# Splitting the constant transfers of an attention-pooling kernel

**Profile.** The page is one execution under the profiler, slowest core; times in us unless marked ns, Lnnn a source line. Parts: engine busy times, 40 slices in busy tenths (PEclk is TensorE's granted clock), DMA queues, the critical chain, the costliest instruction groups (busy, mean ns, idle before and its releaser), DMA issues.

```text
span 163.4 us, 6883 instructions; the slowest of 8 cores (160.3 to 163.4 us)
## 1 busy us (share of the span) xinstructions
PE 146.3 (90%) x2640; PEld 83.8 (51%) x2640; DVE 106.5 (65%) x619; ACT 124.7 (76%) x354; POOL 121.1 (74%) x162
## 2 busy tenths in 40 slices
PE   7749999999999999999999999999999999996020
PEld 3425587545555555555555555555655555542010
DVE  4951002666676967676768686786767676767985
ACT  3155979778988889898989898988888889984000
POOL 0996856959798999989898979899989898603200
PEclk9986988889999999999999999999999999999955
DMA  5999999865667767777676777676777671000000
GB/s 162 230 285 310 323 310 283 254 190 163 186 190 204 199 195 199 192 185 205 187 215 162 194 198 203 191 207 194 206 193 191 164 216 67 4 6 2 0 30 2
DMA packets 10257, 29.00 MB, mean 177 GB/s; under 512 B 1264, under 2 KB 1392, under 8 KB 10224
## 3 DMA queue, kind: packets, MB, share of 16 engines
q1 hardware_dynamic: 10224, 28.56, 61.5%
HBM read 28.42 MB, written 0.13 MB: 175 GB/s over the span
## 4 chain that ended last, share of the span: by engine, by line
PE 83%; DVE 6%; DMA 6%; ACT 1%; SPq 1%; issue 1%; ACTq 0%; DVEq 0%
PE bank L440 42%; PE bank L458 29%; PE bank L473 7%; DMA xs<-in_xT 6%; DVE xs L400 6%; PE bank L490 5%; ACT t L325 1%; SPq L231 1%; ACT bank L311 0%; ACT t L302 0%; DVE part L387 0%; DVE rest L392 0%; SPq L239 0%; SPq L222 0%; DVE masked L379 0%
## 5 line engine op out<-in xcount | busy, mean ns | idle before, releaser
L325 ACT ACTIVATE t<-bank,bias 128x200 f32<-128x200 f32 x256 | 88.6, 429 | 12.9 <-DVE bias L350 5.5
L440 PE MATMUL bank<-xs,wx 128*32 128x200 f32 (+1 forms) x1536 | 85.2, 342 | 3.0 <-DMA xs<-in_xT 2.9
L400 DVE SCALAR_TENSOR_TENSOR xs<-xs,bank 128x200 f32<-128x200 f32 x256 | 74.9, 358 | 16.4 <-PE bank L490 16.4
L440 PEld LDWEIGHTS bank<-xs,wx 128*32 128x32 f32 (+1 forms) x1536 | 54.7, 107 | 41.9 <-issue 27.4
L283 POOL TENSOR_TENSOR wx<-wx_raw,w_xbc 128x320 f32<-128x320 f32 x63 | 56.2, 893 | 7.2 <-PE bank L440 2.6
L458 PE MATMUL bank<-t,w_all 128*9 128x400 f32 (+1 forms) x512 | 58.7, 513 | 0.2 <-ACT t L325 0.2
L273 POOL TENSOR_TENSOR wx_raw<-early_sb 128x320 f32<-128x320 f32 x63 | 45.6, 724 | 3.6 <-DMA early_sb<-in_early 3.6
L302 ACT ACTIVATE t<-bank 128x400 f32<-128x400 f32 x64 | 32.9, 513 | 11.4 <-PE bank L458 11.4
L257 POOL TENSOR_SCALAR part<-rest,later_sb 128x200 bf16<-128x200 f32 x16 | 12.6, 785 | 22.0 <-DVE rest L392 21.9
L400 DVE DVE_READ_ACCUMULATOR xs<-xs,bank 128x1 f32 x256 | 21.3, 83 | 0.0
L458 PEld LDWEIGHTS bank<-t,w_all 128*9 128x9 f32 (+1 forms) x512 | 14.7, 101 | 8.1 <-issue 5.1
(11 more groups left out here) (30 smaller groups left out, 22.9 us busy)
## 6 DMA issues: line engine op xcount, KB each, us to landing
xs<-in_xT SPq DMA_DIRECT2D x64, 400.0 KB, 4.1
valid_i<-in_masks SPq DMA_DIRECT2D x2, 600.0 KB, 7.5
valid_i<-in_masks SPq DMA_DIRECT2D x1, 400.0 KB, 11.4
early_sb<-in_early SPq DMA_DIRECT2D x1, 290.0 KB, 3.3
later_sb<-in_later SPq DMA_DIRECT2D x1, 268.5 KB, 4.8
out<-pooled_sb SPq DMA_DIRECT2D x1, 120.0 KB, 1.7
out<-pooled_sb SPq DMA_DIRECT2D x1, 8.0 KB, 1.4
```

The lines of the kernel that those rows point to most:

```text
L325: last = nc.scalar.activation(t1[:, i % T1BUF, j, :], z1_ps[n][:, m * L:(m + 1) * L], ACT.Tanh, bias=bias1[:, j, i:i + 1], scale=0.5)
L400: nc.vector.scalar_tensor_tensor(x_of(u), x_of(u), 1.0, wide_of(q)[c][:, m * L:(m + 1) * L], ALU.mult, ALU.mult, accum_out=pooled_sb[:, u: ...
L440: last = nc.tensor.matmul(z1_ps[n][at:at + units, m * L:(m + 1) * L], wx[:, i % WBUF, j, h:h + units], x_of(i * CHUNK + j), start=True, st ...
```

**Timings so far.**

| what | value |
|---|---|
| time, median of 3 runs | 165.04 us (164.28 to 165.21) |
| the profiled execution's own time | 165.23 us |
| its span on the slowest core (core 2) | 163.4 us |
| spans of the 8 cores | 160.3 to 163.4 us |
| TensorE matmul busy | 146.3 us, 90% |
| ScalarE busy | 124.7 us, 76% |
| GpSimd busy | 121.1 us, 74% |
| VectorE busy | 106.5 us, 65% |
| HBM read | 28.42 MB |

**Computes.**

```python
q = broadcast(queries)                                     # 2048 x 200 x 128
feats = concatenate([q, x, q - x, q * x], axis=-1)         # 512 features
h = sigmoid(feats @ w1 + b1)                               # 80 units
h = sigmoid(h @ w2 + b2)                                   # 40 units
scores = where(mask != 0, h @ w3 + b3, -2**32 + 1)
return sum(softmax(scores, axis=1) * x, axis=1)            # over the 200 behaviors
```

**Modification.** The queries of the first 16 chunks stay in `early` (388 columns in place of 580, 194 KB). What the second layer needs goes into a new transfer `mid` (240 columns, 120 KB) behind chunk 1. The rest, with the other queries, is `later` (297 columns, 148.5 KB) behind chunk 3. Two blocks of 128 columns that held the same 32 columns four times are kept once. The bias of chunks 16 to 63 is found at step 4, by 24 matmuls into a bank of its own, and four small matmuls for the third layer move there too. The masks follow chunks 5, 10 and 16 in place of 4, 8 and 12.

```diff
-MASK_AFTER = (4, 8, 12)
+MASK_AFTER = (5, 10, 16)
...
+NEAR = 16
+LAST_CONSTANTS_AT = 4
...
-            load_x(0)
-            sp.dma_start(later_sb[:, :], later).then_inc(in_later, 16)
-            for i in range(1, CHUNKS):
+            for i in range(CHUNKS):
                 load_x(i)
+                if i == 1:
+                    sp.dma_start(mid_sb[:, :], mid).then_inc(in_mid, 16)
+                if i == 3:
+                    sp.dma_start(later_sb[:, :], later).then_inc(in_later, 16)
...
# GpSimd
-                q_i = q_all[:, i * CHUNK:(i + 1) * CHUNK]
+                if i == NEAR:
+                    pool.wait_ge(in_later, 16)
+                q_i = q_of(i)
...
# ScalarE
+                if i == NEAR:
+                    act.wait_ge(far_set, CHUNK)
...
# VectorE: at the start
-                nc.vector.tensor_scalar(bias1[:, j, :], z2_ps[:, j * CHUNKS:(j + 1) * CHUNKS], b1_cols[j], 0.5,
+                nc.vector.tensor_scalar(bias1[:, j, 0:NEAR], z2_ps[:, j * NEAR:(j + 1) * NEAR], b1_cols[j], 0.5,
                                         ALU.add, ALU.mult).then_inc(bias1_set, 1)
-            dve.wait_ge(in_later, 16)
+            dve.wait_ge(in_mid, 16)
...
# VectorE: at step 4 (the third layer's constants and user_sel move there as well)
+            def last_constants():
...
+                dve.wait_ge(far_mm, 1)
+                for j in range(CHUNK):
+                    nc.vector.tensor_scalar(bias1[:, j, NEAR:CHUNKS], far_ps[:, j * (CHUNKS - NEAR):(j + 1) * (CHUNKS - NEAR)],
+                                            b1_cols[j], 0.5, ALU.add, ALU.mult).then_inc(far_set, 1)
...
# TensorE
+            def constants_from_later():
+
+                pe.wait_ge(in_later, 16)
+                pe.wait_ge(w2_set, CHUNK)
+                for c in range(TILES):
+                    last = nc.tensor.matmul(const_ps[TILE * c:TILE * (c + 1), 2 * TILE:2 * TILE + 1], shift_w, w3_b3, start=True, stop=True)
+                last.then_inc(shift_mm, 1)
+                first_constants(far_ps, q_far, CHUNKS - NEAR).then_inc(far_mm, 1)
 
             for i in range(STEPS):
                 if i == 0:
                     constants_for_first()
                 if i < CHUNKS:
                     first_layer(i)
-                if i == 0:
+                if i == 1:
                     constants_for_second()
+                if i == LAST_CONSTANTS_AT:
+                    constants_from_later()
```

More of the change, by code:

```diff
@@ L44 @@
 PENALTY = 2.0 ** 96
[L46 to L50, removed]
+NEAR = 16
+Q_NEAR = NEAR * CHUNK
+E_W1 = Q_NEAR
+E_B1 = E_W1 + 4 * H1
+EARLY_COLS = E_B1 + CHUNK
+M_W2 = 0
+M_W2B2 = M_W2 + CHUNK * W2_COLS
+M_ONES = M_W2B2 + H2
+M_SPOT = M_ONES + TILE
+MID_COLS = M_SPOT + CHUNK
+C_Q = 0
+C_PICK = C_Q + USERS - Q_NEAR
 C_USER = C_PICK + 2 * TILE
 C_OFF = C_USER + PART_ROWS
[L53 to L58, removed]
+C_SHIFT = C_OFF + PARTS - 1
+C_W3B3 = C_SHIFT + TILE
 C_W3 = C_W3B3 + 1
 C_END = C_W3 + 2
+LAST_CONSTANTS_AT = 4
 T1BUF = 4
@@ L110, in scores_at, with pooling_program @@
     return g if left == 0 and 0 <= g < GROUPS - 1 else None
-def pooling_program(nc, xT, early, masks, later, outT):
+def pooling_program(nc, xT, early, mid, masks, later, outT):
     fp32, bf16, int32 = mybir.dt.float32, mybir.dt.bfloat16, mybir.dt.int32
@@ L124, in pooling_program @@
         early_sb = sb("early_sb", [128, EARLY_COLS])
-        q_all = early_sb[:, 0:Q_COLS]
-        w1_sb = early_sb[:, Q_COLS:B1_COLS].rearrange("p (c h) -> p c h", h=H1)
+        q_near = early_sb[:, 0:Q_NEAR]
+        w1_sb = early_sb[:, E_W1:E_B1].rearrange("p (c h) -> p c h", h=H1)
+        b1_cols = [early_sb[:, E_B1 + j:E_B1 + j + 1] for j in range(CHUNK)]
+        mid_sb = sb("mid_sb", [128, MID_COLS])
+        w2_rows = mid_sb[:, M_W2:M_W2B2].rearrange("p (j k) -> p j k", j=CHUNK)
+        w2_b2 = mid_sb[:, M_W2B2:M_W2B2 + H2]
+        ones_w = mid_sb[:, M_ONES:M_ONES + TILE]
+        spots = [mid_sb[:, M_SPOT + j:M_SPOT + j + 1] for j in range(CHUNK)]
         later_sb = sb("later_sb", [128, C_END])
+        q_far = later_sb[:, C_Q:C_PICK]
         pick = later_sb[:, C_PICK:C_USER].rearrange("p (m c) -> p m c", m=2)
@@ L130, in pooling_program @@
         taken_off = [later_sb[:, C_OFF + n:C_OFF + n + 1] for n in range(PARTS - 1)]
[L131 to L136, removed]
+        shift_w = later_sb[:, C_SHIFT:C_SHIFT + TILE]
         w3_b3 = later_sb[:, C_W3B3:C_W3B3 + 1]
@@ L169, in pooling_program @@
         z1_ps, z2_ps, wide_ps, score_ps = bank[0:2], bank[2], bank[3:7], bank[7][:, 0:L]
-        const_ps = bank[4]
+        const_ps, far_ps = bank[4], bank[5]
         def z2_of(couple, m):
@@ L178, in pooling_program @@
         e = bank[7][:, L:2 * L]
-        in_early, in_later = sem("in_early"), sem("in_later")
+        in_early, in_mid, in_later = sem("in_early"), sem("in_mid"), sem("in_later")
         in_mask = [sem(f"in_mask{p}") for p in range(len(MASK_PIECES))]
@@ L188, in pooling_program @@
         bias1_set = sem("bias1_set")
+        far_mm = sem("far_mm")
+        far_set = sem("far_set")
+        shift_mm = sem("shift_mm")
         const_mm = sem("const_mm")
@@ L218, in x_of, with q_of @@
             return xs[:, (u // CHUNK) % XBUF, u % CHUNK, :]
+        def q_of(i):
+            if i < NEAR:
+                return q_near[:, i * CHUNK:(i + 1) * CHUNK]
+            return q_far[:, (i - NEAR) * CHUNK:(i - NEAR + 1) * CHUNK]
         @block.sync
@@ L340, in _ @@
             nc.vector.memset(const_ps[:, 0:3 * TILE], 0.0).then_inc(zeroed, 1)
+            nc.vector.memset(far_ps[:, 0:CHUNK * (CHUNKS - NEAR)], 0.0).then_inc(zeroed, 1)
             dve.wait_ge(in_early, 16)
@@ L345, in _ @@
             for u in range(CHUNK):
-                nc.vector.scalar_tensor_tensor(wx[:, 0, u, :], w1_sb[:, 3, :], q_all[:, u:u + 1], w_xbc[:, :],
+                nc.vector.scalar_tensor_tensor(wx[:, 0, u, :], w1_sb[:, 3, :], q_near[:, u:u + 1], w_xbc[:, :],
                                                ALU.mult, ALU.add).then_inc(wx_first, 1)
@@ L356, in _ @@
                                                ALU.mult, ALU.add).then_inc(w2_set, 1)
[L357 to L363, removed]
+            def last_constants():
+                dve.wait_ge(in_later, 16)
+                dve.wait_ge(shift_mm, 1)
+                nc.vector.tensor_tensor(w3_shifted[:, :], const_ps[:, 2 * TILE:2 * TILE + 1], w3_rest, ALU.add).then_inc(w3_shift_set, 1)
+                dve.wait_ge(w3_shift_set, 1)
+                nc.vector.tensor_scalar(w3_pick[:, 0, :], pick[:, 0, :], w3_main, None, ALU.mult).then_inc(w3_set, 1)
+                nc.vector.tensor_scalar(w3_pick[:, 1, :], pick[:, 1, :], w3_shifted[:, :], None, ALU.mult).then_inc(w3_set, 1)
+                nc.vector.tensor_copy(user_sel[:, :, :],
+                                      user_rows.rearrange("p (u a) -> p u a", a=1).broadcast_to([128, PART_ROWS, 128])
+                                      ).then_inc(user_sel_set, 1)
+                dve.wait_ge(far_mm, 1)
+                for j in range(CHUNK):
+                    nc.vector.tensor_scalar(bias1[:, j, NEAR:CHUNKS], far_ps[:, j * (CHUNKS - NEAR):(j + 1) * (CHUNKS - NEAR)],
+                                            b1_cols[j], 0.5, ALU.add, ALU.mult).then_inc(far_set, 1)
             def set_penalty(p):
@@ L404, in _ @@
             for i in range(STEPS):
+                if i == LAST_CONSTANTS_AT:
+                    last_constants()
                 if i in MASK_AT_STEP:
@@ L423, in _ @@
             pe.wait_ge(in_early, 16)
-            pe.wait_ge(zeroed, 4)
+            pe.wait_ge(zeroed, 5)
             def first_layer(i):
@@ L482, in widen @@
                     pe.wait_ge(user_sel_set, 1)
-                    pe.wait_ge(w3_shift_set, 1)
+                    pe.wait_ge(far_set, CHUNK)
                 elif q < BURSTS - 1:
@@ L492, in widen, with first_constants @@
                 last.then_inc(wide_mm, 1)
-            def constants_for_first():
-                pe.wait_ge(w1_mixed, 2)
+            def first_constants(out, q, n):
                 for j in range(CHUNK):
@@ L499, in constants_for_first @@
                         at = TILE * tile_of(j, p)
-                        last = nc.tensor.matmul(z2_ps[at:at + units, j * CHUNKS:(j + 1) * CHUNKS], w_qac[:, h:h + units],
-                                                q_all.rearrange("p (i j) -> p j i", j=CHUNK)[:, j, :], start=True, stop=True)
-                last.then_inc(bias1_mm, 1)
-            def constants_for_second():
+                        last = nc.tensor.matmul(out[at:at + units, j * n:(j + 1) * n], w_qac[:, h:h + units],
+                                                q.rearrange("p (i j) -> p j i", j=CHUNK)[:, j, :], start=True, stop=True)
+                return last
+            def constants_for_first():
+                pe.wait_ge(w1_mixed, 2)
+                first_constants(z2_ps, q_near, NEAR).then_inc(bias1_mm, 1)
+            def constants_for_second():
```

(32 more changed lines are left out.)

**Outcome.** The kernel now needs 0.83% less time.

The kernel after takes 162.84 us (median of 21 runs) where the kernel before takes 164.28 us (median of 21 runs): a ratio of 0.9917, with a 95% interval of 0.9897 to 0.9937. The first three runs of before had a median of 165.04 us, so 0.76 us of the distance from 165.04 is no work of the change. The change gains 0.8%, or about 1.4 us.

What follows compares the result with a forecast made beforehand. TensorE was taken to set the time nearly throughout, first starved by transfers where the change acts. From 165.04 us, 0.25 us (0.9 - 0.65) and 0.6 us for the clock came off: about 164.2 us, range 163.0 to 165.4 us.

Steps and rivals of the forecast that it cites:

- The masks come later but are needed only at step 6, so they change nothing: Masks requested behind later chunks: first needed at step 6, so the forecast gave their move no effect on the time.
- Earlier chunks: Wait for chunk 2 on the slowest core: 244 KB less ahead of it, so it starts about 0.9 us earlier.
- The bias work at step 4: Three quarters of the first bias move to busy step 4: estimated 0.7 us, perhaps 0.1 us hidden, 0.65 us in the sum.
- The reason given: For the step 4 bias matmuls: weight loads pace them, so fewer columns help little; 0.7 us with four more small ones.
- A shorter idle avoids half clock in a bit over half of the cases, 0.6 us: After the idle ahead of chunk 2, half clock cost about 1.0 us on the slowest core; avoiding it gains 0.6 us.
- The case named for the other side: Chunk 2 hardly earlier, idle as long, still half clock, step 4 work stays: near 165.9 us; slower by over 0.5%: 0.12.

**Why the prediction missed.**

The time forecast was 164.2 us, 0.85 us below the 165.04 us of before, in a range of 163.0 to 165.4 us. Measured were 162.84 us and a gain of 1.4 us. The direction was right, the size was short by 0.6 us, and the range missed by 0.16 us. The main cause of the gain is the later place of the masks, to which the prediction gave nothing: alone it brings 0.7 us of the 1.4 us, and without it the rest of the change brings nothing that can be measured.

**"The masks come later but are needed only at step 6, so they change nothing": wrong, and the main cause.** With the masks' place alone changed the kernel took 0.9959 of before (0.9930 to 0.9987), some 0.7 us less, and the mean over all cores fell by 0.75 us, all of what the full change gives there (0.71 us); with the masks alone put back in the changed kernel that mean was again 161.03 us, where before has 161.04, and the time was 0.9984 of before, within noise. The prediction asked when the masks are needed. It had to ask what the masks, 1.6 MB in three loads, keep waiting. They share the DMA engines with TensorE's own instructions, which come in packets of 16 KB. In a second profile of the kernel before, six of eight cores halted at the 932nd instruction, 0.4 to 1.8 us each, in the middle of a run of matmuls without a wait, and went on 1.1 to 1.65 us after the end of such a packet; all 57 halts that were counted, over eight profiles, ended so. With the last masks asked for at 30 us in place of 20 us these halts were gone. They were also gone with at most four chunks of x in flight in place of six and the masks in their old place in the order, and the mean over the cores fell by 0.5 us (standard error 0.2), though the time of the slowest core did not fall beyond noise (ratio 0.9974, 0.9931 to 1.0017). That kernel also asked for the last masks 5 us later, so what is shown is that a shorter line removes the halts, not how much of it each load makes up. When a packet was asked for can't be seen in the traces, so that it stood in line behind the loads is inferred from how the halts came and went. That the halts are all of the 0.75 us is not shown, as they were counted in one profile of each kernel.

The Trainium skill, page "Runtime: NRT & Kernel Launch", section "Instruction fetch mechanics", says that an engine's instructions are refilled in blocks of 16 KiB through a DMA queue of its own and that crossing a block is mostly hidden. The trace agrees on the blocks (21 packets, 0.34 MB); a crossing was often hidden, but not always. With six chunks in flight and the DMA engines 92 to 98% busy between 16 and 32 us, 57 of the 224 crossings looked at (four on each core, seven profiles) cost 0.4 to 2.2 us, from one start to the next. With four chunks in flight and the engines 86% busy none of 32 did.

**Earlier chunks, a gain of 0.9 us at chunk 2: about right.** On the profiled cores the wait for chunk 2 ended at 10.19 us in place of 11.75 us. By ScalarE's start of step 3, the median core was at 13.5 us after, and at 13.7 and 14.3 us in the two profiles of before; so it is 0.2 to 0.8 us for a usual core and more for a late one. It did not reach the end by itself: with the masks put back, the earlier chunks and the split bias together left the mean over the cores where it was (161.03 against 161.04 us).

**The bias work at step 4, a cost of 0.65 us: near.** The same work added to the kernel before lengthened step 4 from 1.8 to 2.3 us, so 0.5 us. The reason given, that weight loads pace these matmuls and fewer columns help little, was wrong: the 24 matmuls took 0.89 us with 64 columns, 0.72 us with 48 and 0.48 us with 16. The sum also took 0.65 us where its own terms, 0.7 less 0.1, give 0.6 us. With the bias left in one piece the mean over the cores was 0.3 us lower and the time the same (ratio 0.9919 against 0.9917): the split of the bias, alone, brought nothing that can be measured.

**Part of this gain was given back later, which the prediction did not have.** In the changed kernel TensorE comes sooner to its 683rd instruction, near 21 to 22 us, and halts there for 0.4 to 1.9 us on six of eight cores. Cores 1 and 7, whose instruction packet began at 19.1 and 19.2 us and ended by 20.7 us, did not halt there; the five cores whose packet began at 19.5 us or later and ended at 21.0 us or later halted 0.75 us or more; core 2 came to its 683rd instruction at 21.4 us, before them (22.0 and 21.9 us), and halted 0.44 us.

**A shorter idle avoids half clock in a bit over half of the cases, 0.6 us: not shown.** Half clock did not become rarer in the profiles. In each of the two profiles of before two of eight cores had a stretch at a granted clock of 0.50 near the start, which began at 9.0 to 11.3 us; in the changed kernel three of eight had one (cores 1, 3 and 7), which began at 7.2 to 8.3 us. Their windows of 8 to 12 us (the third last number is the granted clock):

```profile
8.00:12.00 4.00, 3.34 (x48) 2.40 (x52) 0.76 (x4) 2.48 (x8) 3.84 (x6) 0.57 0.95 296
8.00:12.00 4.00, 3.44 (x56) 2.30 (x55) 0.76 (x4) 2.56 (x8) 3.75 (x6) 0.67 0.98 301
8.00:12.00 4.00, 3.28 (x50) 2.41 (x54) 0.76 (x4) 2.54 (x8) 3.76 (x6) 0.57 0.93 299
```

What changed is how much such a core stands out: in the changed kernel their spans were 160.0 to 160.7 us with a mean of 160.3 us over all cores, where in the two profiles of before they were 161.1 to 163.4 us with means of 161.3 and 161.2 us. Over the runs, the slowest core's mean granted clock rose from 0.959 to 0.967, and its distance over the mean of the cores fell from 1.53 to 0.82 us. Single core spans with a mean clock below 0.96 were 16% before and 5% after; they were 1.4 us longer than the others before and 0.2 us longer after. No single part of the change gives this for sure: the distance was 1.50 us with the masks alone moved, 1.34 us (standard error 0.24) with the masks put back, and 1.36 us with the bias in one piece, there by halts on two cores. So half of the gain, 0.7 us, has no cause that is shown; that the forecast 0.6 us is near it is luck as far as the runs show.

**The range.** It rested on one profile and three runs of before. The three ran 0.76 us above the median of 21, and the profile had a stretch at a granted clock of 0.81 that none of the seven other profiles had, the second one of before among them. At that clock TensorE came to the 932nd instruction at 30.5 to 33.2 us, where it came at 29.6 to 31.2 us in the second profile, and its packet had mostly landed, so the profile hid the very halts that the later masks remove: one core had 0.46 us there, and two had 0.7 and 0.9 us at the 683rd. The case named for the other side, as long an idle and 0.7 us more work, adds up to 165.7 us and not 165.9 us, and either lay outside the stated range.

**What to carry to other kernels.**

A transfer that nobody needs yet is not free when it is asked for: it lengthens the line for all that share the DMA engines, TensorE's own instructions too. An idle stretch put down to "issue" that stands at the same instruction on every core, inside a run of matmuls without a wait, is such a halt; look for an instruction packet that ends 1 to 2 us before it does, and shorten the line (fewer chunks in flight, bulk loads later) before touching the work. And with a time set by the slowest of eight cores, compare the mean and the distance of the slowest apart, over many runs: here each gave half of the gain, and only the first half has a cause that is shown.

**What the runs showed of the hardware.**

- TensorE goes on 1.1 to 1.65 us after the end of an instruction packet that it had to wait for (57 halts in seven of eight profiles; the eighth, with four chunks in flight, has none). In the kernel with 28 small matmuls added, core 1, the packet ends at 29.7 us and matmuls begin at 31.34 us. A packet of 16 KB took 0.9 to 2.3 us.
- The stretch at a granted clock of 0.81 came in one profile of eight, that of the kernel before, on all cores of both dies, for 8.3 to 15.1 us. In all eight profiles all cores ran matmuls from 40 to 140 us at 1.00. The Trainium skill, page "TensorE: Matmul & The Clock Gate", part 1, tells of a peak-current limiter that takes a die to 13/16 of the clock when three of its cores run dense matmuls and holds it while the load lasts. The figure is that of this stretch, but it did not last with the load here, so in these profiles the measurement does not bear the rule out.
